# Other instruction orders at the stage boundaries and in both attentions of a fused transformer kernel, one layer norm in place of two, and an earlier clearing of the routing buffer

## The chip, the cores and the metric

The kernel runs on one core of one Trainium2 chip. The core has five engines that each run an instruction stream of their own, in order: TensorE (PE), VectorE (DVE), ScalarE (ACT), GpSimd (POOL) and SyncE (SP), which here only issues DMAs. The metric is the device time of one execution in microseconds (us). Three executions of the kernel before took 1510.08, 1510.13 and 1505.93 us; the median is 1510.08 us.

## What is computed

x is 16 items of 112 rows of 256 numbers; each item has a context of 375 rows of 128 numbers. All is float32.

```
x = x + cross_attention(norm(x), ctx, Wq, Wkv, Wo)        # 16 heads of 16
x = x + moe(norm(x), router, w1, b1, w2, b2)              # 8 experts, top 2, gelu
x = norm(norm(x)) * ln1_g + ln1_b                         # norm() by the caller, then ln1
x = x + mha(x, x, a1_*)                                   # self attention, 16 heads of 32, masked after the softmax
x = norm(x) * ln2_g + ln2_b
x = x + mha(x, ctx, a2_*)                                 # cross attention, 16 heads of 32
x = x + moe_dense(norm(x), Wg, w1, w2)                    # one relu feed-forward and the two gate weights

mha(x, y):  xn, yn = norm(x)*lnx, norm(y)*lny
            o   = softmax(xn wq (yn wk)^T / sqrt(32)) (yn wv)
            out = x + o li1 + li1_b
            return out + gelu((norm(out)*ln3) li2 + li2_b) li3 + li3_b
```

The two norms in a row are norms of the same rows: the second sees mean 0 and variance var/(var+eps).

## The kernel before

The stages follow each other, and each is a loop over the 16 items, software-pipelined so that steps of neighbouring items interleave:

- a0, first cross attention (0 to 357 us), with the router of the mixture of experts inside: the function `assign_slots` gives each token a row in a DRAM buffer slots_x that has a region for each expert, and `scatter` writes the normed rows there by indirect DMA. `route_vector` then works out which expert each tile of 128 rows has, and where each token's result will be. `zero_tails` clears the 128 rows behind each expert's last one, so that a last tile reads zeros there.
- MoE (366 to 511 us): 35 tiles of 128 rows, five in a loop body, each loaded from slots_x, transposed (L890), multiplied by its expert's weights (L915, L937) and stored to slots_y. SP issues the loads, and in front of the first loop body the weights of the stage behind (`load_a1`).
- a1, self attention (534 to 773 us). For each item POOL gathers its two expert results from slots_y, DVE adds them (`combine`), and three norms follow: nA and nB, the two norms in a row, then POOL's `Residual.affine` (gain, bias, the residual for later), then nC. ACT scales the transposed rows; PE makes queries, keys and values, scores, transposes of the probabilities (L1116), the values product (L1135) and the output projection (L1226); nD norms the result, and PE transposes it (L285, "h") for the feed-forward.
- f1, feed-forward in four groups of four items (773 to 879 us): eight `up` steps of two matmuls, four instructions in the trace, each (L1387; two of the next group's stand ahead) and four `down` steps (L1408) per group.
- a2, second cross attention (880 to 1273 us), with norms nE, nF and nG; heads in eight pairs, whose scores (L342), row maxima (DVE L349), exponentials (ACT L358), transposes (L373, in thirds 0 to 11, copied by DVE L388 or ACT L386) and value products (L401) interleave with the keys (L420), values (L432) and queries (L414) of the same and the next item.
- f2 (1273 to 1385 us), the last router (statistics, transposes, logits L1728, to 1397 us), and f3 (1397 to 1507 us).

The engines synchronize by counters on semaphores, each step waiting for a named count. What order the steps have on an engine is written out by hand in one function per stage and engine, such as `a1_tensor` and `a1_vector`; `pipelined` calls it for each item with the loop's first and last items written out. A step with `it + 3` works three items ahead, one with `it - 1` one behind. A norm is three steps on two engines: `statistics` on DVE (L249, L258), `power` on POOL (L264, L269), `apply` on DVE (L277).

In the attentions PE writes many small results into three PSUM banks in turn. A `Ring` lists these jobs in PE's order; `place` makes PE wait until the job three places earlier has been copied out:

```
ring1 = Ring(li=(-1, u_xo, 1), q0=(1, u_q, 1), t0=(0, u_pt, 1), q1=(1, u_q, 2), t1=(0, u_pt, 2),
             k=(1, u_k, 1), h=(-1, u_htv, 1), t2=(0, u_pt, 3), t3=(0, u_pt, 4), r=(0, u_rv, 1),
             v=(1, u_v, 1), x=(2, u_xtv, 1))
```

## Time and profile before

| of the profiled execution | |
|---|---|
| its time, span in the profile | 1508.82 us, 1506.9 us |
| PE busy | 1364.2 us, 91% |
| DVE busy | 889.0 us, 59% |
| ACT busy | 731.4 us, 49% |
| POOL busy | 399.5 us, 27% |
| instructions | 38154 |
| TensorE clock granted, mean | 0.964 of full speed |
| largest PE group, transposes L373 | 246.1 us, 1536 of 284 ns |

PE is busy for nine tenths of the span. Busy times of the other engines matter only where PE waits for them. The granted clock is given as a share of full speed (2.4 GHz): 0.50 is the lower of its two levels, 1.2 GHz, at which a row of matmuls takes longer. A stage's figures are read from its own stretch, since the stages have different limits. In a timeline row the bracket at the end is how long the engine had sat idle before the row, and what ended it.

### The profile page before, as it was taken

To read this page: it belongs to the slowest core of one execution; us is meant where nothing else is said; L and a number is where in the kernel's file an instruction comes from. 1 tells how busy PE (TensorE), PEld (TensorE's weight loads), DVE (VectorE), ACT (ScalarE), POOL (GpSimd) and SP (SyncE) were. 2 spreads that over 40 slices of the span, in tenths; PEclk is the share of its full clock that TensorE was granted. 3 is DMA by queue.
4 is the path that set the end of the run, shared out by engine and by line. 5 is a ranking of instruction groups with operands and counts; after the bars stand their busy time and mean duration, and the time that the engine had idled before them with its cause. 6 is when DMAs were issued, how large, how long until landed. Compare 5 with 4: busy or idle time off the path is not lost.

```text
span 1506.9 us, 38154 instructions
## 1 busy us (share of the span) xinstructions
PE 1364.2 (91%) x11646; PEld 1018.7 (68%) x11647; DVE 889.0 (59%) x2446; ACT 731.4 (49%) x2345; POOL 399.5 (27%) x932
## 2 busy tenths in 40 slices
PE   6999999994999568888989989999999998998999
PEld 4767676763899456766757667777677775675666
DVE  4889998984222267787620148788878874123201
ACT  3666666661344146666631246666666665211211
POOL 0112222211000267777410113343333432001000
PEclk9999999995999879999989999999999999999899
DMA  3111111135122100000400000000000000000000
GB/s 103 45 46 50 50 31 50 50 99 190 61 70 71 43 19 20 18 12 18 154 1 6 4 8 12 7 10 5 10 7 8 10 0 2 1 1 1 13 12 25
DMA packets 42771, 50.62 MB, mean 34 GB/s; under 512 B 4704, under 2 KB 36176, under 8 KB 42576
## 3 DMA queue, kind: packets, MB, share of 16 engines
q1 hardware_dynamic: 39056, 41.89, 9.0%
q0 software_dynamic: 3072, 7.34, 1.6%
q8 instruction: 38, 0.62, 0.2%
q10 hardware_dynamic: 576, 0.52, 0.1%
q14 instruction: 29, 0.24, 0.1%
HBM read 37.69 MB, written 12.06 MB: 33 GB/s over the span
## 4 chain that ended last, share of the span: by engine, by line
PE 37%; issue 34%; POOL 17%; DVE 8%; DMA 1%; ACT 1%; POOLq 1%; SPq 1%; DVEq 0%; ACTq 0%
PE psum L1408 7%; PE psum L1387 7%; PE psum L937 4%; PE psum L915 4%; PE psum L373 3%; PE psum L342 3%; DVE nmax L349 2%; POOL junk L226 2%; DVE work L388 2%; PE psum L420 2%; POOL arena L1053 2%; POOL work L1021 1%; POOL arena L1056 1%; PE psum L432 1%; POOL arena L1061 1%
## 5 line engine op out<-in xcount | busy, mean ns | idle before, releaser
L358 ACT ACTIVATE wa<-psum,nmax 112x375 f32<-112x375 f32 x512 | 286.2, 571 | 196.7 <-DVE nmax L349 178.6
L349 DVE TENSOR_REDUCE nmax<-psum 112x2 f32<-112x750 f32 x256 | 227.4, 929 | 41.7 <-PE psum L342 39.9
L373 PE MATMUL psum<-const,wa 112*125 112x112 f32 x1536 | 246.1, 284 | 3.5 <-DVE work L490 0.5
L373 PEld LDWEIGHTS psum<-const,wa 112*125 112x125 f32 x1536 | 201.2, 190 | 34.9 <-issue 22.9
L388 DVE COPY work<-psum 125x448 f32<-125x448 f32 x256 | 156.7, 614 | 5.1 <-PE psum L373 5.0
L342 PE MATMUL psum<-work 32*112 32x375 f32 x1024 | 120.4, 524 | 6.7 <-issue 3.6
L226 POOL TENSOR_TENSOR junk<-const 1x1 f32<-1x1 f32 x256 | 49.6, 194 | 286.4 <-DMA slots_y<-work 153.5
L401 PEld LDWEIGHTS psum<-work 125*32 125x32 f32 x3072 | 70.3, 110 | 70.3 <-issue 55.3
L1408 PE MATMUL psum<-arena 128*112 128x256 f32 x512 | 113.2, 380 | 0.8 <-ACT arena L1397 0.6
L1408 PEld LDWEIGHTS psum<-arena 128*112 128x112 f32 x512 | 90.0, 177 | 22.9 <-issue 2.3
L358 ACT ACTIVATION_READ_ACCUMULATOR wa<-psum,nmax (+1 forms) x512 | 103.7, 202 | 0.0
L401 PE MATMUL psum<-work 125*32 125x112 f32 x3072 | 101.5, 265 | 2.2 <-DVE work L388 1.7
L1399 ACT ACTIVATE arena<-psum,cols 128x448 f32<-128x448 f32 x64 | 39.9, 633 | 127.6 <-PE psum L1408 85.8
L1387 PE MATMUL psum<-arena 128*128 128x448 f32 (+1 forms) x256 | 101.7, 551 | 0.0
L285 PE MATMUL psum<-const,work 112*128 112x112 f32 x288 | 50.4, 276 | 53.6 <-DVE work L277 41.7
L1109 ACT ACTIVATE work<-psum,nmax 112x112 f32<-112x112 f32 x256 | 86.1, 388 | 21.8 <-DVE nmax L1100 21.8
L386 ACT ACTIVATE work<-psum 125x448 f32<-125x448 f32 x128 | 69.8, 545 | 45.6 <-PE psum L373 44.4
L1071 ACT ACTIVATE work<-psum,cols 128x112 f32<-128x112 f32 (+1 forms) x112 | 46.0, 473 | 72.9 <-PE psum L285 57.7
L285 PEld LDWEIGHTS psum<-const,work 112*128 112x128 f32 x288 | 31.1, 145 | 72.3 <-issue 51.1
L1387 PEld LDWEIGHTS psum<-arena 128*128 128x128 f32 x256 | 49.0, 195 | 43.6 <-issue 42.6
L1198 PE MATMUL psum<-work,wa 128*128 128x112 f32 x512 | 70.2, 289 | 2.8 <-ACT work L1071 1.5
L342 PEld LDWEIGHTS psum<-work 32*112 32x112 f32 x1024 | 40.3, 171 | 46.9 <-issue 31.8
(232 smaller groups left out, 2529.9 us busy)
## 6 DMA issues: line engine op xcount, KB each, us to landing
work<-slots_x SPq DMA_DIRECT2D x35, 128.0 KB, 2.0
slots_y<-work SPq DMA_DIRECT2D x35, 128.0 KB, 1.7
arena<-in_w1e SPq DMA_DIRECT2D x16, 256.0 KB, 2.7
arena<-in_w2e SPq DMA_DIRECT2D x16, 256.0 KB, 3.2
work<-in_ctxT SPq DMA_DIRECT2D x16, 187.5 KB, 2.4
work<-in_ctx SPq DMA_DIRECT2D x16, 187.5 KB
wa<-in_a_li SPq DMA_DIRECT2D x2, 1024.0 KB, 8.1
arena<-in_a_li SPq DMA_DIRECT2D x2, 1024.0 KB, 8.8
```

Of the source, the lines that this page charges most:

```text
L226: ge.tensor_tensor(junk2[:, word("gpsimd")], k["eps"][0:1, :], k["eps"][0:1, :], ALU.add)
L285: ins = te.transpose(bank[:, cb * rows_:(cb + 1) * rows_], src[:, cb * P:(cb + 1) * P], ident[0:rows_, 0:rows_])
L342: ins = te.matmul(psS[0:S, r, 0:L], self.Q[32 * r:32 * r + 32, way * self.chunks + c, :], self.KT[32 * r:32 * r + 32, c, :], start=True, s ...
L349: ve.tensor_reduce(nmax[:, 2 * p:2 * p + 2], psS[0:S, r:r + 2, 0:L], AX.X, ALU.max, negate=True).then_inc(self.mx.sem, 1)
L358: ae.activation(self.Pr[:, 2 * (p % 4) + i, :], psS[0:S, r, 0:L], ACT.Exp, bias=nmax[:, 2 * p + i:2 * p + i + 1], accum_out=sums[:, bass.d ...
L373: ins = te.transpose(bank[0:LK, i * S:(i + 1) * S], self.Pr[:, 4 * (g % 2) + r, kb * LK:(kb + 1) * LK], ident[0:S, 0:S])
L388: ve.tensor_copy(dst, of).then_inc(self.ptv.sem, 1)
L401: ins = te.matmul(psO[32 * r:32 * r + 32, c * S:(c + 1) * S], self.V[:, way * self.chunks + c, kb, 32 * r:32 * r + 32], self.PT[:, g % 2, ...
L1109: ae.activation(Pr1[:, r, c_, :], psS[0:S, r, c_ * S:(c_ + 1) * S], ACT.Exp, bias=nmax[:, 4 * r + c_:4 * r + c_ + 1], accum_out=sums[:, ba ...
L1198: ins = te.matmul(bank[:, i * S:(i + 1) * S], w[:, cb, XH(g)], x[:, cb, :], start=cb == 0, stop=cb == CB - 1)
L1387: ins = te.matmul(psS[:, f % 4, 0:GS], self.w1[:, cb, XH(f)], hT[:, cb, bass.ds(g * GS, GS)], start=cb == 0, stop=cb == CB - 1)
L1408: ins = te.matmul(psT[0:S, q % 2, 0:C], hid[:, f, q * S:(q + 1) * S], self.w2[:, f, :], start=f == 0, stop=f == FB - 1)
```

## The change

Seven parts:

1. Between a0 and MoE. The last rows of `next_slot` are copied when item 13 has its slots, not after item 15, so that clearing the tails (now 352 rows each, eight DMAs, all on SP) can start earlier; POOL's scatter of item 14 waits for it. `assign_slots` of item 14 stands behind the router's norm of item 15 on DVE. The second half of `route_vector` is a step of its own (`route_tokens`) behind the third tile's expert weights, and `load_a1` stands on SP behind the load of the fifth tile instead of in front of the fourth's.
2. ACT activates a dummy word with Gelu before MoE and with Exp before a1 and a2, which loads the function table there.
3. nA and nB become one norm: the variance is multiplied by 1 + eps and eps squared is added before the power -0.5. nA's statistics, power and apply and the buffer y0 go.
4. The front of a1 is written out: the gathers of items 0 and 1 go out at once into two buffers, and the norms' steps come in an order of their own.
5. a1's steps are in another order: on PE the transpose h follows t2 and t3; POOL, DVE and ACT get matching orders, with two items ahead instead of three or four on DVE and POOL.
6. Feed-forward `up` steps of the first group stand among the last items' steps of the stage before: five of f1 in a1, five of f2 in a2, three of f3 between the last router steps. In f2's last group the router's steps stand between the `down` steps.
7. All of a2's order, on PE, ACT and DVE, with a rearranged `ring2`.

The diff, cut:

```diff
                 ge.wait_ge(*self.c_mv(b))
-                ge.tensor_tensor(self.veps, self.mv[:, :, 1], k["eps"][0:r, :].broadcast_to([r, n]),
-                                 ALU.add).then_inc(self.c_rs.sem, 1)
+                if self.twice:
+                    pool_gate()
+                    ge.tensor_scalar(self.veps, self.mv[:, :, 1], 1.0 + EPS, EPS * EPS, ALU.mult,
+                                     ALU.add).then_inc(self.c_rs.sem, 1)
+                else:
...
             ve.wait_ge(*c_rank(b))
             step(1, ve.tensor_tensor(pos0, bank[0:S, 0:E], next_slot, ALU.add))
             step(2, ve.tensor_tensor(next_slot, bank[0:S, E:2 * E], next_slot, ALU.add))
+            if is_item(b, B - 1 - LATE):
+                ve.tensor_copy(tail[:, :], next_slot[0:1, :]).then_inc(c_tl.sem, 1)
...
         def scatter(b):
             ge.wait_ge(*c_slot(b, 5))
             ge.wait_ge(*c_xs(b))
+            if is_item(b, B - LATE):
+                ge.wait_ge(*c_tails(0))
             pool_gate()
...
-                if g == 2 and has(it - 2):
+                if g == 2 and has(it - 2) and not is_item(it, B):
                     assign_slots(it - 2, ring0.bank("rank"))
...
                         ve.wait_ge(*c_xs(it - 2))
                     nr.apply(it - 1, X[:, it - 1, :], xr)
+                if g == 3 and is_item(it, B):
+                    assign_slots(it - 2, ring0.bank("rank"))
...
             if c_slot.due(B - 1):
                 ve.wait_ge(*c_slot(B - 1))
-            ve.tensor_copy(tail[:, :], next_slot[0:1, :]).then_inc(c_tl.sem, 1)
...
 
+        def route_tokens():
...
-        def zero_tails(eng, experts):
+        def zero_tails(eng):
+
+
             eng.wait_ge(*c_tl(0))
-            for e in experts:
-                at = eng.value_load(tail[0:1, e:e + 1], min_val=0, max_val=E * ROOM - P)
-                eng.dma_start(slots_x[bass.ds(at, P), :], zeros[:, 0, :]).then_inc(c_tails.sem, 16)
+            n = LATE * S + P
+            for e in range(E):
+                at = eng.value_load(tail[0:1, e:e + 1], min_val=0, max_val=E * ROOM - n)
+                eng.dma_start(slots_x[bass.ds(at, n), :].rearrange("(p r) c -> p r c", r=4),
+                              zeros[0:n // 4, 0:4, :]).then_inc(c_tails.sem, 16)
 
...
-            if is_first(it):
-                load_a1()
             for u in range(R):
                 j, r, turn_ = tile_of(it, u, -3)
                 if has(turn_, TILES // R):
                     m_load(j, r, turn_)
+                if is_first(it) and u == 1:
+                    load_a1()
...
+        def early_up1(it, which, f):
+
+            if is_item(it, which):
+                if f < 4:
+                    te.wait_ge(*u_e(B - 1, 4 * f + 4))
+                f_1.up(0, f)
+
+        def early_act1(it, which, f):
...
             if has(it):
                 u_scores(it)
             if has(it - 1):
                 li1(it - 1, ring1.place("li", it - 1))
+            early_up1(it, B, 4)
             if has(it + 1):
                 u_qproj(it + 1, 0, ring1.place("q0", it + 1))
             if has(it):
                 u_transpose(it, 0, ring1.place("t0", it))
+            early_up1(it, B - 1, 0)
             if has(it + 1):
                 u_qproj(it + 1, 1, ring1.place("q1", it + 1))
             if has(it):
                 u_transpose(it, 1, ring1.place("t1", it))
+            early_up1(it, B - 1, 1)
...
+        def a1_front_gpsimd():
+            gather(0)
+            gather(1)
+            nB.power(0)
+            r1.affine(0)
+            nC.power(0)
+            nB.power(1)
+            r1.bias(0)
+            r1.affine(1)
+            gather(2)
+
...
+        ring2 = Ring(t9=(-1, *x2.third(9)), q1=(0, x2.q, 2), t10=(-1, *x2.third(10)), t11=(-1, *x2.third(11)),
+                     v1=(0, x2.v, 2), h=(-2, v_htv, 1), r=(-1, x2.rv, 1), k2=(0, x2.kt, 3), t0=(0, *x2.third(0)),
+                     v2=(0, x2.v, 3), t1=(0, *x2.third(1)), v3=(0, x2.v, 4), k3=(0, x2.kt, 4), ctx=(1, x2.ctx, 1),
+                     t2=(0, *x2.third(2)), t3=(0, *x2.third(3)), out=(-1, v_xo, 1), t4=(0, *x2.third(4)),
+                     t5=(0, *x2.third(5)), x=(1, x2.xtv, 1), k0=(1, x2.kt, 1), t6=(0, *x2.third(6)), v0=(1, x2.v, 1),
+                     t7=(0, *x2.third(7)), q0=(1, x2.q, 1), k1=(1, x2.kt, 2), t8=(0, *x2.third(8)))
...
+            if has(it):
+                copy_values2(it, 1, ring2.bank("v1"))
+            if later(it + 1):
+                rows2_statistics(it + 1)
+            if has(it):
+                x2.row_max(it, 2)
+            if later(it + 1):
+                rows2_apply(it + 1)
+            if has(it):
+                x2.row_max(it, 3)
+                copy_third(x2, ring2, it, 0)
+                copy_values2(it, 2, ring2.bank("v2"))
...
+                if has(g, GROUPS):
+                    f_2.down(g, q)
+                if q == 0 and has(g - 1, GROUPS):
+                    transpose_g(g * GB - 1)
+                    logits_g(g * GB - 2)
+                if q == 2 and has(g - 1, GROUPS):
+                    logits_g(g * GB - 1)
+                if last and q > 0:
+                    transpose_g(g * GB + q - 1)
+                if last and q > 1:
+                    logits_g(g * GB + q - 2)
...
-                zero_tails(eng, range(1, E, 2))
                 route_scalar()
+                table(ACT.Gelu)
                 pipelined(eng, moe_scalar, TILES // R, ahead=1)
+                table(ACT.Exp)
                 pipelined(eng, a1_scalar, B, ahead=2, behind=1)
                 pipelined(eng, f1_scalar, GROUPS, ahead=1, peel=1)
+                table(ACT.Exp)
                 pipelined(eng, a2_scalar, B, ahead=1, behind=2)
                 pipelined(eng, f2_scalar, GROUPS, ahead=1, behind=1)
...
-                pipelined(eng, a1_vector, B, ahead=3, behind=1)
+                a1_front_vector()
+                pipelined(eng, a1_vector, B, ahead=2, behind=1, peel=3)
```

`nB` is now made with `twice=True`. The functions a2_tensor, a2_scalar and a2_vector, loops over four quarters of an item before, are straight lists of the same steps in the new order; the last piece but one above is from a2_vector.

Three places in the instruction streams. Lines of the changed kernel are further down by 11 to 94 (L1116 is L1159, L1387 is L1481, L277 is L293, L349 is L365). First PE at the end of a1, items 14 and 15 (L1135 values, L1094 scores, L1226 output projection, L285 transposes). Before:

```order
L1226 MATMUL psum<-wa,work 112x256 x4
L1116 MATMUL psum<-const,work 112x112 x8
L285 MATMUL psum<-const,work 128x112 x2
L1116 MATMUL psum<-const,work 112x112 x8
L285 MATMUL psum<-const,work 128x112 x4
L1135 MATMUL psum<-work 32x112 x16
L1226 MATMUL psum<-wa,work 112x256 x4
L285 MATMUL psum<-const,work 128x112 x2
L1387 MATMUL psum<-arena,wa 128x448 x20
L1408 MATMUL psum<-wa,arena 112x256 x32
```

and after:

```order
L1269 MATMUL psum<-wa,work 112x256 x4
L1159 MATMUL psum<-const,work 112x112 x4
L1481 MATMUL psum<-arena,wa 128x448 x2
L1159 MATMUL psum<-const,work 112x112 x4
L1481 MATMUL psum<-arena,wa 128x448 x2
L1159 MATMUL psum<-const,work 112x112 x8
L1481 MATMUL psum<-arena,wa 128x448 x2
L301 MATMUL psum<-const,work 128x112 x6
L1178 MATMUL psum<-work 32x112 x16
L1481 MATMUL psum<-arena,wa 128x448 x2
L1269 MATMUL psum<-wa,work 112x256 x4
L1481 MATMUL psum<-arena,wa 128x448 x2
```

Behind these the changed kernel has the last h (L301 x2) and then the other five `up` steps (L1481 x10). The first five (L1481 x2 each) have moved up among the transposes L1159 and next to the last output projection L1269, and an h (part of L301 x6) has moved behind the transposes.

Then POOL between MoE and a1, from the first gather on (the DMA rows are gathers, [waits ...] names the semaphore that a row waits for; combine is DVE's addition). Before:

```order
L1021 DMA work<-slots_y,idx_b 112x256 x2
L264 TENSOR_TENSOR nA_stat<-nA_stat,const 112x1 [waits n0_mv]
L269 TENSOR_TENSOR nA_stat<-nA_stat,const 112x1 [waits n0_rs]
L226 TENSOR_TENSOR junk<-const 1x1 [waits combine]
L1017 COPY idx_b<-idx 112x2
L226 TENSOR_TENSOR junk<-const 1x1 [waits idx_b]
L1021 DMA work<-slots_y,idx_b 112x256 x2
L264 TENSOR_TENSOR nB_stat<-nB_stat,const 112x1 [waits nr_mv]
L269 TENSOR_TENSOR nB_stat<-nB_stat,const 112x1 [waits nr_rs]
L1050 TENSOR_TENSOR work<-work,first 112x256 [waits nr_xh,rows]
L226 TENSOR_TENSOR junk<-const 1x1 [waits r1_xa]
L1053 TENSOR_TENSOR arena<-work,first 112x256
```

and after:

```order
L1049 DMA work<-slots_y,idx 112x256 [waits m_st3,m_st2,m_st4,m_st1,m_st0]
L1049 DMA work<-slots_y,idx 112x256
L231 TENSOR_TENSOR junk<-const 1x1
L1055 COPY idx_b<-idx 112x2
L231 TENSOR_TENSOR junk<-const 1x1 [waits idx_b]
L1059 DMA work<-slots_y,idx_b 112x256 x2
L231 TENSOR_TENSOR junk<-const 1x1 [waits nr_mv]
L277 ISA
L277 TENSOR_SCALAR nB_stat<-nB_stat 112x1
L285 TENSOR_TENSOR nB_stat<-nB_stat,const 112x1 [waits nr_rs]
L1089 TENSOR_TENSOR work<-work,first 112x256 [waits nr_xh,rows]
L231 TENSOR_TENSOR junk<-const 1x1 [waits r1_xa]
```

The second gather no longer stands behind nA's power and the wait for combine, and nB's power is the first norm step.

Last DVE in the loop body of a2 (L1466 copies values, L249 to L277 are norm nE of the next item, whose power POOL works out between L258 and L277; L349 row maxima of scores 2 and 3; L388 the copies of thirds 0 and 1). Before:

```order
L1466 COPY work<-psum 125x384
L277 TENSOR_SCALAR work<-work,nX_stat 125x128 x3
L223 MEMSET junk 1x1
L249 BN_STATS nE_stat<-arena 112x6
L223 MEMSET junk 1x1
L258 BN_AGGR nE_stat<-nE_stat 112x2
L277 TENSOR_SCALAR wa<-arena,nE_stat 112x256
L349 TENSOR_REDUCE nmax<-psum 112x2 x2
L388 COPY work<-psum 125x448
L1466 COPY work<-psum 125x384
```

and after:

```order
L293 TENSOR_SCALAR work<-work,nX_stat 125x128 x3
L1560 COPY work<-psum 125x384
L228 MEMSET junk 1x1
L260 BN_STATS nE_stat<-arena 112x6
L228 MEMSET junk 1x1
L269 BN_AGGR nE_stat<-nE_stat 112x2
L365 TENSOR_REDUCE nmax<-psum 112x2
L293 TENSOR_SCALAR wa<-arena,nE_stat 112x256
L365 TENSOR_REDUCE nmax<-psum 112x2
L404 COPY work<-psum 125x448
L1560 COPY work<-psum 125x384
```

One row maximum now stands between nE's aggregate (L269) and its apply (L293); besides, the values copy (v1) and the applies of the context's norm nX have changed places.

## Rows read from the trace of the kernel before

**Rows 1.** Timeline of PE at the first MoE tiles: start, us, instruction, idle before

```profile
371.74 1.95 PE L915 MATMUL psum<-work,arena 128*128 128x128 f32 x16
379.03 0.69 PE L890 MATMUL psum<-const,work 128*128 128x128 f32 x2 [5.35 <-DMA work<-slots_x]
379.51 3.62 PE L915 MATMUL psum<-work,arena 128*128 128x128 f32 x16
382.93 2.85 PE L937 MATMUL psum<-arena,work 128*128 x8
```

**Rows 2.** Timeline of DVE, last slots of a0 and the norm behind

```profile
347.35 0.17 DVE L583 TENSOR_TENSOR LG<-psum,LG 112x8 f32<-112x8 f32 x1
...
348.32 0.42 DVE L249 BATCH_NORM_STATS2 nr_stat<-X 112x6 f32<-112x256 f32 x1
```

**Rows 3.** Timeline of SP's queue: half of the tail clearing

```profile
358.35 3.76 SPq L849 DMA_DIRECT2D slots_x<-arena  x4
```

**Rows 4.** Timeline of PE at the front of a1

```profile
534.47 0.60 PE L285 MATMUL psum<-const,work 112*128 112x112 f32 x2 [23.72 <-DVE work L277]
...
544.78 1.05 PE L1094 MATMUL psum<-work 32*112 32x112 f32 x32
```

**Rows 5.** Timeline of ACT: function table before a1's first exponentials

```profile
546.84 1.28 ACT L1109 ACT_TABLE_LOAD   x1
```

**Rows 6.** Values product of three items of a1, PE's timeline

```profile
573.30 0.54 PE L1135 MATMUL psum<-work 112*32 112x112 f32 x13
...
728.48 0.45 PE L1135 MATMUL psum<-work 112*32 112x112 f32 x9 [0.17 <-issue]
...
741.12 0.40 PE L1135 MATMUL psum<-work 112*32 112x112 f32 x8
```

**Rows 7.** Busy us of PE, PEld, DVE, ACT, POOL in 11 items of a1

```profile
575.00:728.50 153.50, 136.20 (x1403) 104.93 (x1397) 123.58 (x361) 99.54 (x448) 114.45 (x256) 1.00 0.13 43
```

**Rows 8.** Waits of PE in the same stretch: total us, times, longest

```profile
PE psum L285 <- DVE work L277: 12.7, 22, 0.9
```

**Rows 9.** DVE's applies of nC and nA in the same stretch, by form

```profile
L277 DVE TENSOR_SCALAR work<-arena,nC_stat 112x256 f32 x11 | 9.7, 881 | 0.8
...
L277 DVE TENSOR_SCALAR work<-X,nA_stat 112x256 f32 x11 | 4.4, 403 | 0.0
```

**Rows 10.** Waits of PE from 755 to 775 us, end of a1

```profile
PE psum L285 <- DVE work L277: 4.2, 2, 2.7
PE psum L1116 <- ACT work L1109: 1.7, 2, 0.9
```

**Rows 11.** Timeline of PE at the end of a1 and start of f1

```profile
766.75 3.73 PE L1226 MATMUL psum<-wa,work 128*112 128x256 f32 x8 [0.89 <-DVE work L1168]
...
773.41 16.91 PE L1387 MATMUL psum<-arena,wa 128*128 128x448 f32 x40
```

**Rows 12.** Busy us of the engines in 900 to 1258 us, a2

```profile
900.00:1258.00 358.00, 345.14 (x3637) 256.48 (x3636) 287.72 (x739) 233.34 (x689) 126.11 (x296) 1.00 0.03 7
```

**Rows 13.** Waits of PE in the same stretch of a2

```profile
PE psum L432 <- DVE work L388: 11.2, 14, 0.8
```

**Rows 14.** Timeline of PE at the end of a2

```profile
1263.11 0.78 PE L401 MATMUL psum<-work 125*32 125x112 f32 x24 [1.66 <-DVE work L388]
...
1268.47 1.95 PE L1226 MATMUL psum<-arena,work 128*112 128x256 f32 x8 [0.90 <-DVE work L466]
1273.13 0.38 PE L285 MATMUL psum<-const,wa 112*128 112x112 f32 x2 [2.71 <-DVE wa L277]
1273.35 15.21 PE L1387 MATMUL psum<-arena 128*128 128x448 f32 x40
```

**Rows 15.** Waits of PE from 1385 to 1400 us, last router

```profile
PE psum L1728 <- DVE wa L1717: 3.7, 4, 0.9
```

**Rows 16.** Timeline of PE: f2's last `down` and f3's first `up` steps

```profile
1381.09 3.69 PE L1408 MATMUL psum<-arena 128*112 128x256 f32 x16
...
1396.65 17.95 PE L1387 MATMUL psum<-arena 128*128 128x448 f32 x40
```

More of the change, by code:

```diff
@@ L73, in is_first, with is_item @@
     return isinstance(item, int) and item == 0
+def is_item(item, which):
+    return isinstance(item, int) and item == which
 class Turns:
@@ L118 @@
 IDLE = TILES - B * S * TOP // P
+LATE = 2
 SLOTS = E * ROOM + IDLE * P
@@ L1427, in scalar_ahead @@
                 for f in range(2):
-                    if has(g + 1, GROUPS):
+                    if has(g + 1, GROUPS) and not (is_first(g + 1) and f < self.early):
                         self.act(g + 1, f)
```

488 lines of the change are left out of this document (300 added, 188 removed).

## The prediction

> **What bounds the kernel now.** The page gives PE 91% of the span, so nearly all the kernel can lose is what PE waits and what it does at half clock, 9% together. I therefore read PE's waits stage by stage, then PE's timeline wherever they pile up, and the other engines only for what PE waited for.
>
> In a1, eleven items take from 573.30 to 728.48 [rows 6], 14.11 us each, with PE busy 136.20 of 153.50 us [rows 7], or 12.5 an item. Its main wait is for the applies of norms on DVE ahead of the h transpose: 12.7 us in 22 waits [rows 8]. The next item, for which nothing is gathered ahead any more, takes 741.12 - 728.48 = 12.64 us [rows 6]: PE's own work sets that one. In a2 PE is busy 345.14 of 358 us [rows 12]; 11.2 of the other 12.9 us are one wait an item, values L432 behind a transpose's copy [rows 13]. The rest stands at the seams. Between MoE and a1 PE is idle for 23.72 us [rows 4]. At the first MoE tiles it waits for a load and runs at half clock [rows 1]. At the ends of a1 and a2 and at the last router it waits for norms [rows 10, 14, 15].
>
> **The change part by part.** Savings are in us of PE's path, which sets the end.
>
> *a0 to MoE, 9.5.* The load of tile 3 ends a wait of 5.35 us [rows 1]. It was issued behind a1's weights; now it stands in front of them, and the wait goes. The three-tile stall also costs clock: the tile behind it takes 3.62 + 2.85 us, where L915 takes 1.95 at full clock [rows 1]. If L937's share is in proportion (2.85 x 1.95 / 3.62 = 1.5), half clock costs 3.0; L937 overlaps its neighbours, so I take 2.6. The slots of item 14 leave the path of the last norm: 348.32 - 347.35 = 1.0 [rows 2]. Clearing the tails, four issues in 3.76 us on SP and as many on ACT [rows 3], leaves the path before the first load; the load also waited for the end of DVE's routing, so I count only 1.2. Sum 10.15, less 0.65 because tile 5's load now follows a1's weights. Bounds: 0, if the clock stays low and the wait moves to tile 5; 11.
>
> *Front of a1, 4.5.* PE's first transpose comes at 534.47 and the first scores at 544.78 [rows 4]. Without nA and with two gathers at once the transpose can come 8 us sooner. But the third gather now stands behind the affine steps of item 1 on POOL, and its combine heads DVE's list for the first item, before the queries' copies. Following DVE's list by hand I get 2.2 us for the first scores. The function table's 1.28 us lies between the first maxima and exponentials [rows 5]; it moves to where ACT idles, 1.2. One norm fewer in the first items: 1.1. Bounds 2 and 9.
>
> *a1's items, 15.* nA takes about 1.05 us of DVE an item away and 0.85 of POOL (its apply alone is 4.4 / 11 = 0.40 [rows 9], the rest statistics). DVE falls from 123.58 / 11 = 11.2 us an item [rows 7] to about 10.2 busy. More important is the place: h now stands behind t2 and t3 on PE, 1.1 us of matmuls for nD's chain to hide under. I expect 12.8 an item, 0.3 over PE's busy time. 14.11 - 12.8 = 1.3 on eleven items is 14.4, and 0.6 more for the first. Bounds 0 and 17.
>
> *a1 to f1, 9.* Half of the ten first `up` steps, L1387 x40 in 16.91 us [rows 11], moves into PE's waits of the last two items. A step is 15.21 / 10 = 1.52 us at full clock, if f1's cost what f2's do [rows 14]. There is room: 4.2 + 0.89 us of waits on the norms and the division [rows 10, 11] and two short ones on the last exponentials. With PE kept busy, the half-clock price of L1226 (3.73 against 1.95 in a2 [rows 11, 14]) and of the ups (16.91 - 15.21) goes too: 1.8 + 1.7. 5.5 of waits and 3.5 of clock make 9. Bounds 6 and 10.
>
> *f1 to a2: 0.* The table load there already lies under PE's work.
>
> *a2's items, 10.* v3 waits in the ring for the copy of third 0, 0.8 us in 14 items [rows 13]. DVE makes that copy behind the row maxima 2 and 3, and these stood behind nE's apply, which waits for POOL's power. Now one maximum fills that wait, so the copy comes earlier by nearly a microsecond. Walking through the new ring, every bank is free 0.1 to 0.8 us before PE wants it. That is thin, so I give 1.2 of the 11.2 back. Bounds 0 and 11.5.
>
> *a2 to f2, 5.5.* Waits of 1.66, 0.90 and 2.71 and a short one [rows 14], in all 6.0; five ups of 1.52 = 7.6 us fill all but 0.5 (the last norm's chain is the longest). Bounds 4 and 7.
>
> *Last router and f3, 8.* Before: from the last `down`'s end, 1381.09 + 3.69 = 1384.8, to the first `up` at 1396.65 lie 11.9 us [rows 16], with 3.7 of waits for copies [rows 15], one for the last norm and PE's own steps in it. Half clock adds 17.95 - 15.21 = 2.7 for the ups [rows 14, 16]: 14.6. After: three applies each about 0.95 late, a static copy 0.7, the PE steps themselves 3.4 at full clock, 7.0 in all. 14.6 - 7.0 = 7.6, and 0.4 for the ups placed between the last steps. Bounds 5 and 10.
>
> Sum: 9.5 + 4.5 + 15 + 9 + 0 + 10 + 5.5 + 8 = 61.5. The profiled execution took 1508.82, 1.3 below the median of the runs. 1508.8 - 61.5 = 1447.3 for a profiled run, **1448.5** for a median.
>
> **Table load and rule.** The row shows 1.28 us for the load alone [rows 5]; the sum above goes by it. The Trainium skill ("ScalarE: Activation LUTs", section "What ACT_TABLE_LOAD costs") gives about 1.28 us for the load and 1.38 for a drain, 2.66 per switch. By it the front of a1 would save 1.4 more and the sum would be 62.9. ACT's timeline shows no separate drain, so I don't use it.
>
> **The rivals.**
>
> *a1 keeps its period.* With nA gone and POOL's list changed, applies on DVE and affines on POOL may collide: nC's apply takes 881 ns, nA's, the same operation on the same size, 403 [rows 9]. Something already doubles one DVE instruction an item. POOL's busy share is 114.45 / 153.5 = 75% [rows 7] and its list is serial with DVE's. Were three or four more DVE instructions doubled, 0.4 each, and h to wait for them, 1.3 us an item would be lost again: 15 less, 1463.5. The Trainium skill ("SBUF — State Buffer", section "Who interferes with whom") says that VectorE and GpSimd share a port pair, which one of them holds for a whole instruction; that is such a mechanism, and nC's 881 ns agrees with it. Against it: only that one form of the norms shows it, and the new order has fewer instructions to collide.
>
> *a2 keeps its period.* The wait for third 0's copy becomes one for ACT: the copy of keys 2 now stands before numerators 2 and 3. It would eat the 10: 1458.5. The hand schedule speaks against it, its thin margins for it. Both together: 1473.5.
>
> *The front of a1 gives all it can*, 4.5 more: 1444.
>
> *Slower.* The fixed order of a2 makes PE wait for ACT in each item, because a late copy of keys 2 delays eight exponentials, and with them the transposes. To use up the other 51.5 us it must make an item 51.5 / 15 = 3.4 us longer than now; that is where it decides. ACT is busy 233.34 of 358 us, 65% [rows 12]; of an item of 24.6 us (the stage's 393 by 16) it idles 8.6, and 3.4 of these would have to fall on PE's path. At 5 us an item the time is 1448.5 + 10 + 75 = 1533.5. I see no such chain.
>
> *It does not do what it says.* The clearing grows to 8 x 352 KB and runs at the end of a0, while item 13's scatter is under way; if it holds that and the last scatters up for as long as the load gained, the first part gives nothing, 1458, like the a2 rival.
>
> **How the numbers follow.** Forecast as summed (within 6 us of 1448.5) 0.56; a1 keeps its period 0.13; a2 keeps its period, or the first part gives nothing, 0.15; two of them 0.06; front in full 0.06; slower 0.02; no effect 0.02. The forecast's own range is 1442 to 1455. For 8 in 10 I go from 1436, the sum with upper bounds in three seams, to 1472, just short of the double case; the 0.56, the 0.06 below and most of the single rivals are inside. A difference of less than 0.3%, 4.5 us, can't be told from none here. All cases but the last two are faster: 0.96, within 0.3% 0.02, slower 0.02.
>
> **What would show it.** Tile 3's transpose of MoE without a wait, and L915 at 1.95 us by the third tile. Reckoned from MoE's end, a1's first transpose 8 us sooner and its first scores only 2, held up by the copy of the queries. a1's items 12.8 us apart, with h's wait on DVE under 0.2 us each. a2's items 0.7 us closer together, L432's wait gone. Five ups among the transposes at the end of a1 and a2 at full clock, and no granted clock of 0.5 at 1.39 ms. The prediction is wrong at its largest term if the values products of a1 stay 14 us apart, or if a2's ring waits reappear under ACT's name.

## The result and the profile after

Four executions of the changed kernel took 1441.28 to 1444.5 us, median 1441.98; the kernel before took 1509.48 (median of four). The ratio is 0.9557, 95% interval 0.9545 to 0.9569: 67.5 us less, where 61.5 were forecast. The page of the changed kernel: busy us and share of the span for each engine, and the granted clock in 40 slices.

```profile
span 1439.4 us, 37957 instructions
...
PE 1342.1 (93%) x11646; PEld 1015.9 (71%) x11647; DVE 871.4 (61%) x2366; ACT 728.1 (51%) x2348; POOL 389.6 (27%) x913
...
PEclk9999999996899969999999999999999999999999
```

PE's busy time fell by 22 us and its idle time by 45 (span 1506.9 to 1439.4). Its instructions are as many as before; what is less in "busy" is half clock and waits too short to be listed.

The same marks in both timelines of PE (us) divide the 67.5 us. "First down" is the first L1408 (now L1502) row of a feed-forward, "ctx" the context's transposes of an item in a2 (L1471, now L1565).

| stretch | before | after | change | forecast |
|---|---|---|---|---|
| start to first MoE transpose | 366.34 | 366.42 | +0.1 | |
| to the end of MoE | 144.42 | 135.71 | -8.7 | -9.5 with the row above |
| to a1's first values product | 49.23 | 44.19 | -5.0 | -4.5 |
| to its thirteenth | 168.49 | 155.75 | -12.7 | -15 |
| to f1's first down | 61.68 | 50.98 | -10.7 | -9 |
| to a2's first ctx | 90.03 | 90.03 | 0 | 0 |
| to its sixteenth | 350.12 | 327.72 | -22.4 | -10 |
| to f2's first down | 58.09 | 55.62 | -2.5 | -5.5 |
| to the end | 218.54 | 212.98 | -5.6 | -8 |

The sum was nearly right because a2's items gave twice their term and the other terms together gave 6 us less than theirs. That these errors offset each other is luck.

Timeline of PE at the first MoE tiles, changed kernel (start, us, line, operation, count):

```profile
366.42 0.66 PE L920 MATMUL psum<-const,work 128*128 128x128 f32 x2 [11.87 <-DMA work<-slots_x]
...
371.31 1.95 PE L945 MATMUL psum<-work,arena 128*128 128x128 f32 x16
...
373.52 1.95 PE L945 MATMUL psum<-work,arena 128*128 128x128 f32 x16
375.30 1.89 PE L967 MATMUL psum<-arena,work 128*128 x8
```

The 5.35 us wait of [rows 1] is gone, and from the second tile on L945 takes 1.95 and L967 1.89 us, at full clock (1.00 granted in 371.3 to 380 us). But the first transpose is no sooner than before, though PE's last router step ends 1.5 us sooner. A wait of DVE in 345 to 367 us (total, times, longest) and a row of POOL say why:

```profile
DVE idx_b L607 <- DMA slots_x<-wa,idx_b: 2.8, 1, 2.8
```

```profile
350.04 0.18 POOL L231 TENSOR_TENSOR junk<-const 1x1 f32<-1x1 f32 x1 [1.78 <-DMA slots_x<-arena]
```

The last slots wait for the scatter of item 14 to have read its indices, and that scatter (POOL's next step) had waited for the clearing of the tails, whose transfers write slots_x from arena.

Timeline of PE at the front of a1, changed kernel:

```profile
517.59 0.60 PE L301 MATMUL psum<-const,work 112*128 112x112 f32 x2 [15.46 <-DVE work L293]
...
528.53 3.75 PE L1216 MATMUL psum<-wa,work 128*112 128x512 f32 x4 [2.85 <-DVE work L1256]
533.59 0.61 PE L301 MATMUL psum<-const,work 112*128 112x112 f32 x2 [1.30 <-DVE work L293]
534.12 1.85 PE L1137 MATMUL psum<-work 32*112 32x112 f32 x32
```

From MoE's end (502.13) the first transpose comes after 15.5 us instead of 23.7, the first scores (534.12) after 32.0 instead of 34.0 [rows 4]. In between PE waits 2.85 us for the queries' copy and 1.30 for item 1's norm. As followed, 8 us sooner and then only 2.

### The profile page after: what moved, and what is told of

It is laid out like the page before. It is cut to its first block, busy times and chain, and to the rows that moved or that the text cites. A ratio compares the mean times of both kernels' runs of the same rounds, so it can differ in the third digit from the quotient of the medians.

```text
span 1439.4 us, 37957 instructions
## 1 busy us (share of the span) xinstructions
PE 1342.1 (93%) x11646; PEld 1015.9 (71%) x11647; DVE 871.4 (61%) x2366; ACT 728.1 (51%) x2348; POOL 389.6 (27%) x913
## 4 chain that ended last, share of the span: by engine, by line
PE 66%; issue 12%; DVE 9%; POOL 8%; ACT 2%; DMA 2%; SPq 1%; DVEq 0%; POOLq 0%; ACTq 0%
PE psum L1502 11%; PE psum L1481 9%; PE psum L389 9%; PE psum L358 6%; PE psum L436 5%; PE psum L945 4%; PE psum L967 4%; PE psum L417 4%; PE psum L448 4%; PE psum L430 3%; DVE nmax L365 2%; DVE work L404 2%; PE psum L301 2%; PE psum L1269 2%; ACT work L1152 2%
## 5 line engine op out<-in xcount | busy, mean ns | idle before, releaser
L365 DVE TENSOR_REDUCE nmax<-psum 112x2 f32<-112x750 f32 x256 | 229.7, 934 | 43.7 <-PE psum L358 40.9
L389 PE MATMUL psum<-const,wa 112*125 112x112 f32 x1536 | 239.7, 283 | 5.3 <-DVE work L404 3.1
L389 PEld LDWEIGHTS psum<-const,wa 112*125 112x125 f32 x1536 | 204.1, 190 | 41.7 <-issue 17.9
L1502 PE MATMUL psum<-arena 128*112 128x256 f32 x512 | 115.1, 384 | 0.8 <-ACT arena L1491 0.6
L1502 PEld LDWEIGHTS psum<-arena 128*112 128x112 f32 x512 | 91.0, 179 | 23.3 <-issue 2.3
L1481 PE MATMUL psum<-arena 128*128 128x448 f32 (+1 forms) x256 | 101.3, 545 | 0.0
L443 ACT ACTIVATE work<-psum 128x375 f32<-128x375 f32 x96 | 46.4, 483 | 65.7 <-PE psum L436 64.0
L301 PE MATMUL psum<-const,work 112*128 112x112 f32 x288 | 49.9, 274 | 30.6 <-DVE work L293 18.0
L1481 PEld LDWEIGHTS psum<-arena 128*128 128x128 f32 x256 | 47.9, 192 | 40.8 <-issue 39.8
L1114 ACT ACTIVATE work<-psum,cols 128x112 f32<-128x112 f32 (+1 forms) x112 | 46.4, 476 | 53.8 <-PE psum L301 40.1
L945 PE MATMUL psum<-work,arena 128*128 128x128 f32 x560 | 69.5, 278 | 0.0
```

Source lines behind the costliest of these rows:

```text
L301: ins = te.transpose(bank[:, cb * rows_:(cb + 1) * rows_], src[:, cb * P:(cb + 1) * P], ident[0:rows_, 0:rows_])
L365: ve.tensor_reduce(nmax[:, 2 * p:2 * p + 2], psS[0:S, r:r + 2, 0:L], AX.X, ALU.max, negate=True).then_inc(self.mx.sem, 1)
L389: ins = te.transpose(bank[0:LK, i * S:(i + 1) * S], self.Pr[:, 4 * (g % 2) + r, kb * LK:(kb + 1) * LK], ident[0:S, 0:S])
L945: ins = te.matmul(psH[:, r, fb * P:(fb + 1) * P], w1r[:, r, cb, fb * P:(fb + 1) * P], xgT[:, r, cb, :], start=cb == 0, stop=cb == CB - 1)
L1481: ins = te.matmul(psS[:, f % 4, 0:GS], self.w1[:, cb, XH(f)], hT[:, cb, bass.ds(g * GS, GS)], start=cb == 0, stop=cb == CB - 1)
L1502: ins = te.matmul(psT[0:S, q % 2, 0:C], hid[:, f, q * S:(q + 1) * S], self.w2[:, f, :], start=f == 0, stop=f == FB - 1)
```

## Experiments

All times are medians. Each kernel ran beside the kernel before on the same chip; where two variants are compared I use stretches of their profiles, since the kernel before itself moved from 1503.5 to 1509.5 us between sessions. In rows of busy times (x...) is the number of instructions, and the last three numbers are the granted clock, the busy share of the DMA engines and GB/s.

### Parts alone, in the kernel before

b_fold makes one norm of two in a1 and nothing else: nB's statistics take nA's place, its power and apply stay.

```diff
                 ve.wait_ge(*c_cmb(it + 3))
-                nA.statistics(it + 3, X[:, it + 3, :])
+                nB.statistics(it + 3, X[:, it + 3, :])
...
-                nA.apply(it + 3, X[:, it + 3, :], y0)
...
-                nB.statistics(it + 3, y0)
...
-                nB.apply(it + 3, y0, xb1)
+                nB.apply(it + 3, X[:, it + 3, :], xb1)
...
-                nA.power(it + 3)
```

> The kernel before with one norm for two in a1 and nothing else: nB's three steps stay where they were, nA's are gone. Theory (it is the place of the h transpose behind t2 and t3 that frees a1): h's wait for DVE stays, items stay at 13.8 to 14.1 us against 14.11, the time falls by 1 to 4 us. Rival (DVE and POOL were too full, nA's 1 us of work is what was in the way): items at 13.0 to 13.3 us, as in the changed kernel (13.02), the time falls by 11 to 15 us.

The expectation says that nB's steps stay where they were; in the kernel that ran, nB's statistics stand earlier, at nA's place. The kernel with them left at their own place is f_place below.

1490.75 against 1506.5 us, ratio 0.9895 (0.9879 to 0.9912): 15.8 us less. Busy us of PE, PEld, DVE, ACT, POOL over eleven of a1's items, b_fold and then the changed kernel:

```profile
566.24:708.89 142.65, 135.75 (x1453) 105.96 (x1453) 116.85 (x307) 99.82 (x452) 108.95 (x249) 1.00 0.13 44
```

```profile
558.61:702.07 143.46, 135.80 (x1454) 107.82 (x1454) 109.19 (x306) 101.14 (x452) 107.65 (x251) 1.00 0.15 48
```

142.65 / 11 = 12.97 us an item, and 143.46 / 11 = 13.04 in the changed kernel. The old order with one norm is as fast as the new order with one norm. The front too: from MoE's end the first scores come after 31.4 us and the first values product after 43.9, in the changed kernel after 32.0 and 44.2. Of my theory nothing was left: the gain needs no new order. The rival held, and the runs of the next section say what in nA's 1 us of work it was. Whether the new order with both norms would also be faster is not shown. Of the 15.8 us, 1.6 are in a2 (348.5 us from the first to the sixteenth ctx for 350.1), where b_fold leaves every step as it was; no run says why.

b_a2 puts in a2's new order alone (ring2, a2_tensor, a2_scalar, a2_vector of the changed kernel, without early steps).

> The kernel before with the new order of a2 on PE, ACT and DVE and its ring, without early up steps, and nothing else. The stage came out 1.62 us an item shorter where the prediction had 0.7. Theory 1 (all of it is a2's order, the rest being ring waits too short to be listed): an item 22.5 us, the time falls by 20 to 23 us. Theory 2 (half of it comes from elsewhere, such as earlier stages that leave ACT's table, DMAs or the clock in another state): the time falls by 9 to 12 us.

1488.69 us, ratio 0.9886 (0.9866 to 0.9905): 17.8 less, at 22.42 us an item (mean of thirteen, from the third ctx to the sixteenth), the changed kernel's 22.45. Theory 1 held for the items; the total missed its 20 to 23. It is less than 22 because the seam behind a2 got longer, 63.7 us from the last ctx to f2's first down against 58.1: in that profile the `up` steps took 16.91 us instead of 15.21, and the last output projection 3.73 instead of 1.95, with 0.74 of the clock granted in 1230 to 1250 us, where the kernel before had 1.00 at this place. Part of that comes and goes without a2's order: the same seam takes 59.3 to 61.1 us in b_fold, b_load and the three f_ kernels, whose a2 is the old one, and 58.1 in the kernel before. Against these six kernels b_a2's seam is 2.6 to 5.6 us longer.

b_load issues a1's weights behind tile 5's load.

```diff
-            if is_first(it):
-                load_a1()
             for u in range(R):
...
+                if is_first(it) and u == 1:
+                    load_a1()
```

> The kernel before with load_a1 issued behind the fifth tile's load, and nothing else. Theory: tile 3's wait of 5.35 us goes and with it 2.6 us of half clock, less 0.65: the time falls by 7 to 8.7 us, the first MoE transpose stays near 366.3. Rival (the clock stays low, or the wait moves to tile 5): it falls by under 5 us.

1501.09 us, ratio 0.9958 (0.9942 to 0.9975): 5.4 less. The whole missed the 7 to 8.7 us of the theory, the MoE stage itself met them: it went from 144.42 to 137.32 us, 7.1 less. Behind a2, where nothing was changed, this profile has the `up` steps at 18.07 us instead of 15.21 and gives 2.9 back.

### What one norm for two took away

Three kernels put one thing each back into b_fold: idle work on DVE, idle work on POOL, and the late place of the statistics.

f_dve, in a1_vector:

```diff
+                ve.tensor_scalar(y0, X[:, it + 3, :], 1.0, 0.0, ALU.mult, ALU.add)
...
+                ve.bn_stats(spare[:, 0:6], X[:, it + 3, :])
+                ve.bn_stats(spare[:, 6:12], X[:, it + 3, 0:32])
```

f_pool, at the head of a1_gpsimd:

```diff
+                ge.tensor_tensor(spare[:, 0:1], k["eps"][0:S, :], k["eps"][0:S, :], ALU.add)
+                ge.tensor_tensor(spare[:, 1:2], k["eps"][0:S, :], k["powm"][0:S, :], ALU.pow)
```

f_place, in a1_vector, from behind the first row maximum to behind the second mask:

```diff
                 ve.wait_ge(*c_cmb(it + 3))
-                nB.statistics(it + 3, X[:, it + 3, :])
...
                 u_mask(it, 1, ring1.bank("t1"))
+            if has(it + 3):
+                nB.statistics(it + 3, X[:, it + 3, :])
```

> The kernel before with one norm for two (b_fold, 12.97 us an item in a1), plus idle work on DVE alone: a 112x256 tensor_scalar where nA's apply was and two bn_stats where nB's statistics were, into buffers that nobody reads, some 1 us an item. Theory 1 (what nA cost was DVE's time, which delayed the applies and copies that PE waits for): items back at 13.6 to 14.1 us, 8 to 16 us slower than b_fold. Theory 2 (it was POOL's time or the chain of the two norms): items stay below 13.3 us, under 4 us slower.

> b_fold plus idle work on POOL alone: a 112x1 add and a 112x1 power, as nA's, at the head of POOL's list, waiting for nothing, some 0.75 us an item. Theory (POOL's list was the bound through the collisions with DVE): items at 13.5 to 14.1 us. Rival (POOL has room, 1.4 us idle an item more in b_fold than before): items stay at 13.0 to 13.2 us.

> b_fold with the one norm's statistics at their late place (behind the second mask), as nB's were before, so that the work of nA is gone but the chain to affine and nC starts as late as before. Theory (the chain was the cause: nB's power, affine and nC came too late): items at 13.6 to 14.1 us. Rival (the work): items stay at 13.0 to 13.2 us, within 3 us of b_fold.

| kernel | us an item in a1 | median | ratio (interval) |
|---|---|---|---|
| before | 14.11 | 1506.26 | |
| b_fold | 12.97 | 1490.75 | 0.9895 (0.9879 to 0.9912) |
| f_dve | 13.43 | 1494.09 | 0.9938 (0.9914 to 0.9961) |
| f_pool | 12.96 | 1487.93 | 0.9904 (0.9873 to 0.9935) |
| f_place | 13.72 | 1497.99 | 0.9944 (0.9924 to 0.9965) |

POOL's work costs nothing. DVE's costs 0.46 us an item, between the theories. The late place costs 0.75. Together 1.21, of 1.14 to be explained: the larger part was the place of the statistics, and with it the start of the chain behind them, the smaller part DVE's time. PE's waits in f_place, ten items (total us, times, longest):

```profile
PE psum L290 <- POOL work L1156: 4.9, 10, 0.5
PE psum L290 <- DVE work L282: 4.7, 9, 0.5
```

The late statistics hold up nB's power on POOL; POOL's spread of the reciprocals (L1156) stands behind it, and PE's transposes of these wait for the spread, a wait that the kernel before did not show under that name. In b_fold it lists 2.0 us in 11 items.

### a2's items

a_max2 is the changed kernel with one DVE swap undone.

```diff
                 rows2_statistics(it + 1)
-            if has(it):
-                x2.row_max(it, 2)
-            if later(it + 1):
                 rows2_apply(it + 1)
             if has(it):
+                x2.row_max(it, 2)
                 x2.row_max(it, 3)
```

> The changed kernel with row maximum 2 of a2 back behind nE's apply on DVE, as before. Theory (the wait for POOL's power in front of the maxima made third 0's copy late, and v3 waited for it): 0.8 to 1.1 us an item come back, the time rises by 11 to 16 us. Rival (PE's own new order and ring give the slack, DVE's swap is not needed): it rises by 0 to 3 us.

1454.98 us, 13.0 above the changed kernel, which ran in another session; of this, 10.2 lie in a2, from the first ctx to the sixteenth (337.9 against 327.7 us). An item takes 23.11 us against 22.45. The wait is back where it was, PE's timeline:

```profile
971.57 0.59 PE L389 MATMUL psum<-const,wa 112*125 112x112 f32 x4
972.55 0.92 PE L448 MATMUL psum<-arena,work 128*125 128x128 f32 x6 [0.40 <-DVE work L404]
```

So the mechanism was right, and with 0.66 us an item smaller than the 0.8 to 1.1 expected. The wait is listed with 0.4 us and costs 0.66: four transposes, after which the next row starts 0.43 us later where nothing waits, here hold 972.55 - 971.57 = 0.98, and the row behind the wait takes 0.92 instead of 0.83. The kernel before, one item of its a2, shows the same for three waits:

```profile
1022.98 0.59 PE L373 MATMUL psum<-const,wa 112*125 112x112 f32 x4
1023.55 1.15 PE L414 MATMUL psum<-work,arena 128*128 128x112 f32 x8
...
1028.67 0.60 PE L373 MATMUL psum<-const,wa 112*125 112x112 f32 x4
1029.33 0.92 PE L432 MATMUL psum<-arena,work 128*125 128x128 f32 x6
...
1034.65 0.59 PE L373 MATMUL psum<-const,wa 112*125 112x112 f32 x4
1036.05 0.92 PE L432 MATMUL psum<-arena,work 128*125 128x128 f32 x6 [0.81 <-DVE work L388]
```

Only the last carries a bracket. It holds PE 1.40 - 0.43 = 0.97 us, not 0.81; the other two, 0.57 and 0.66 from row to row, hold 0.14 and 0.23 without one. With the slower row behind each (1.15 for 1.06, 0.92 for 0.83 twice) the three cost 1.6 us. The changed kernel at one of these places and one whole item:

```profile
955.26 0.59 PE L389 MATMUL psum<-const,wa 112*125 112x112 f32 x4
955.69 1.06 PE L430 MATMUL psum<-work,arena 128*128 128x112 f32 x8
```

```profile
945.85:968.35 22.50, 22.50 (x244) 17.41 (x243) 19.77 (x52) 15.38 (x48) 9.09 (x21) 1.00 0.03 9
```

0.43 from row to row, and PE busy for 22.50 of 22.50 us, where the kernel before has 23.16 of 24.10:

```profile
1011.90:1036.00 24.10, 23.16 (x243) 17.20 (x243) 19.41 (x52) 15.62 (x48) 8.93 (x22) 1.00 0.03 8
```

### The early up steps

a_early0 is the changed kernel without early steps in all three seams (early=0, and the calls of up and act in them left out).

> The changed kernel with no up steps among the last items of a1 and a2 and none between the last router steps; all three feed-forwards start as before. Theory (the ups fill the seams' waits): the time rises by 11 to 16 us, a1 to f1 by 8 to 10, a2 to f2 by 2 to 4, f3 by 1 to 3. Rival (much of the seams' gain, 10.7 + 2.5 + 5.5 us, comes from the new orders): it rises by under 7 us.

1465.3 us, 23.3 above the changed kernel, more than the theory's 11 to 16. By the marks: a1 to f1 10.3 more (61.23), a2 to f2 10.1 more (65.73), f2 and f3 3.6 more. The middle one was expected to be 2 to 4. PE's timeline there without early steps, and with them:

```profile
1214.93 3.08 PE L389 MATMUL psum<-const,wa 112*125 112x112 f32 x12
...
1221.82 3.72 PE L1269 MATMUL psum<-arena,work 128*112 128x256 f32 x8 [0.89 <-DVE work L482]
1228.26 0.61 PE L301 MATMUL psum<-const,wa 112*128 112x112 f32 x2 [2.72 <-DVE wa L293]
1228.66 17.80 PE L1479 MATMUL psum<-arena 128*128 128x448 f32 x40
```

```profile
1202.51 0.69 PE L389 MATMUL psum<-const,wa 112*125 112x112 f32 x4 [1.49 <-DVE work L404]
1203.88 1.35 PE L417 MATMUL psum<-work 125*32 125x112 f32 x24 [0.68 <-issue]
1205.16 2.61 PE L1481 MATMUL psum<-arena 128*128 128x448 f32 x4
...
1213.95 1.90 PE L1269 MATMUL psum<-arena,work 128*112 128x256 f32 x8
...
1218.89 7.69 PE L1481 MATMUL psum<-arena 128*128 128x448 f32 x20
```

Without them the last transposes, the output projection (3.72 us for 1.90) and the first seven of the 40 `up` matmuls (17.80 us for all, for 15.2) run at half clock: 0.50 is granted from 1214 to 1232 us, behind waits of 1.49 and 0.68. With them the same two waits come, but PE has an `up` at 1205.16; the granted clock is 0.69 in 1202.5 to 1208 us and 1.00 behind that, and two rows are slow (1.35 us for 0.78, and 2.61 for four matmuls that take 1.68 later).

### The router, the tails and the front

a_router swaps DVE's apply of the router's norm with the add of the next down; a_best puts the static copy and the logits' copy ahead of the add too, and has a_gather2's edit.

```diff
+                    if last and f > FB:
+                        router_apply(g * GB + f - FB - 1)
+                    if last and f > FB + 1:
+                        copy_g_static(g * GB + f - FB - 2)
+                    if last and f > FB + 2:
+                        copy_logits_g(g * GB + f - FB - 3)
                     f_2.add(g, f - FB)
-                    if last and f > FB:
-                        router_apply(g * GB + f - FB - 1)
```

> The changed kernel with one swap on DVE in f2's last group: the apply of the router's norm stands ahead of the add of the next down step instead of behind it. Theory (three transposes wait 1.5 to 1.8 us each because the apply stands behind an add that waits for a down of 3.7 us): the waits go and the time falls by 4 to 5 us. Rival (the apply waits for POOL's power, or the late clock eats it): it falls by under 1.5 us.

> The changed kernel with two edits: the third gather of a1's front ahead of item 0's bias and item 1's affine (as in a_gather2), and in f2's last group DVE's apply of the router's norm, the static copy and the copy of the logits all ahead of the next add. Theory (in a_router the transposes still waited 1.3 to 1.6 us for the static copy of the item before, which stood behind the add): the three waits, 5.2 us in the changed kernel, fall under 1 us in all, and from f2's first down to the end it is 4 to 5 us shorter than the 213.0 us of the changed kernel; the whole is 4 to 7 us faster than it. Rival (the transposes then wait for another copy or the norm's chain): under 1.5 us.

a_router took 1442.28 us, a_best 1439.8 (ratio to before 0.9563, 0.9546 to 0.9581): neither can be told from the changed kernel, and both theories missed. From f2's first down to the end the changed kernel has 213.0 us, a_router 212.4 and a_best 212.0. PE's waits in the last router, changed kernel and a_best (L301 transposes, L1874 is the static copy, L1890 that of the logits, L1885 the logits, L1728 before):

```profile
PE psum L301 <- DVE wa L1874: 5.2, 3, 1.8
```

```profile
PE psum L301 <- DVE wa L1874: 3.2, 3, 1.6
PE psum L1885 <- DVE LG L1890: 0.7, 1, 0.7
```

The apply was not the cause, as a_router's waits of 1.3 to 1.6 us showed, and the copies that a_best moved were so only in part: 5.2 us became 3.9. The trace of a_best shows what the first of its waits is for:

```profile
1313.62 0.42 DVE L1857 TENSOR_TENSOR X<-psum,arena 112x256 f32<-112x256 f32 x1 [1.52 <-PE psum L1502]
1314.70 0.38 DVE L1874 COPY wa<-psum 128x224 f32<-128x224 f32 x1
1315.22 0.38 PE L301 MATMUL psum<-const,wa 112*128 112x112 f32 x2 [1.64 <-DVE wa L1874]
```

The copy at 1314.70 is that of item 11, the last item of the group before. It comes from f2_vector's other list, the steps for the group before, which a_best left behind the add (1313.62, item 13) and its statistics. The second copy (1319.50) waits for item 11's logits on PE, which stand behind a `down`, and the third (1329.34) stands behind the apply of the last item's norm, which waits 1.00 us for POOL's power. So the three waits have three causes. That moving these steps would take them away is not shown.

a_tails has the clearing as before, late, on two queues, 128 rows each.

> The changed kernel with the clearing of the tails as before: 128 rows each, after all items have their slots, half on SP and half on ACT. Theory (item 14's scatter, late by its wait for the early clearing, costs DVE 2.8 us, which eats what the early clearing saves): DVE's wait goes, the clearing is back on the path, the first MoE transpose and the time stay within 1.5 us of the changed kernel. Rival (the early clearing saves its 3.8 us of issues): 2 to 4 us slower.

1438.76 us (1437.53 to 1447.5), ratio 0.9581 (0.9546 to 0.9616), no difference to the changed kernel that can be told. The scatter's wait on DVE is 0.4 us instead of 2.8:

```profile
349.55 0.17 DVE L605 CAST idx_b<-LG 112x2 uint32<-112x2 f32 x1 [0.38 <-DMA slots_x<-wa,idx_b]
```

From the router's last step on PE (347.83) to the first MoE transpose (359.52) it takes 11.7 us, in the changed kernel 12.4 (354.03 to 366.42), in the kernel before 10.8. In the five other variants of the changed kernel, whose code is the same here, it is 11.3 to 13.0, so that 11.7 and 12.4 can't be told apart. That these marks lie 6 to 7 us earlier is not the edit: in this execution PE had full clock in 10 to 35 us, where the changed kernel's was granted 0.86 (f_dve, with the stage as before, also had full clock and has the mark at 359.43). The early clearing saves nothing, as the theory said: with it the stretch is longer than before in every profile. To take the tails one item earlier still (LATE = 3, item 13's scatter waiting for them) is no way out in this order of steps: the engines then wait for each other in a circle, and the kernel never ends.

a_gather2 puts the third gather of a1's front ahead of item 0's bias and item 1's affine.

> The changed kernel with the third gather of a1's front ahead of item 0's bias and item 1's affine on POOL. Theory (the combine of item 2 heads DVE's list, so that the copy of the queries and PE's value projection, 2.85 us, wait for it): first scores 2 to 3 us sooner. Rival (item 1's affine, 3 us later, holds up its norm, which the first scores' neighbours need): 0 to 2 us slower.

1440.41 us, ratio 0.9571 (0.9543 to 0.9598). The first scores come 29.5 us after MoE's end instead of 32.0, as expected: the wait for the queries' copy falls from 2.85 to 0.30 us, and that for item 1's norm, which also lies ahead of the scores, grows from 1.30 to 3.08. But the first values product comes only 0.3 us sooner, 43.9 for 44.2. The stretch between the two marks took 12.20 us in the changed kernel and 14.41 here, with the same steps (the second number of each row is its length):

```profile
534.12:546.32 12.20, 10.79 (x92) 8.83 (x91) 8.91 (x22) 8.41 (x39) 8.54 (x20) 0.85 0.07 21
```

```profile
533.06:547.47 14.41, 13.34 (x91) 11.29 (x90) 8.64 (x22) 8.50 (x39) 9.03 (x23) 0.66 0.07 18
```

The granted clock is 0.85 there and 0.66 here. a_tails, without this edit, has 14.15 us at 0.68, and its first values product comes after 46.4. So at a like clock the edit is worth the whole 2.5 us, and in this profile the clock took 2.2 of them back. The theory held; what the rival expected is there, a longer wait for item 1's norm, but it didn't make the kernel slower.

## Why the prediction held, and where it did not

The sum, the sign and the range were right; two of its steps were not, and three terms were sized wrong beyond the bounds that I gave each: a2's items (22.4, bounds 0 and 11.5), a2 to f2 (2.5, bounds 4 and 7) and a1 to f1 (10.7, bounds 6 and 10).

**a0 to MoE.** The load's term held: 7.1 us in b_load, of 7.3 (5.35 + 2.6 - 0.65). "Leaves the path" for slots and tails, 2.2 us, failed. What SP waited for ahead of the first MoE load, in the kernel before and in the changed one:

```profile
SPq L880 <- DMA slots_x<-arena: 1.2, 1, 1.2
```

```profile
SPq L2074 <- DVE junk L843: 14.3, 1, 14.3
```

Before, the clearing held the load 1.2 us longer than the routing did, to 364.15 us. Now the routing on DVE is last, at 364.36: its 2.8 us behind item 14's scatter take what the early clearing could give. I had costed the clearing only as a mishap in a rival; the question to ask was who waits behind the scatter. The 1.0 for the slots didn't come either: a_tails, without the early clearing, has its first transpose at 359.52, and f_dve, with the old stage and the same full clock in 10 to 35 us, at 359.43. Why not is open.

**Front of a1.** 5.0 for 4.5, and the two first marks came as followed. The credit was wrong, though: b_fold, with the old front, has the same 44 us, and its first scores come no later. One norm less gives all of it, the new front nothing on top that can be seen; the first values product comes 44.2 to 46.4 us behind MoE's end in the profiles that share the changed kernel's front, so that a microsecond here can't be told. The table load's 1.2 can't be isolated: b_fold still loads it at the old place, for 1.28 us right ahead of its first exponentials, and reaches the first values product no later.

**a1's items.** 12.7 for 15, and the step "more important is the place: h now stands behind t2 and t3" failed. The norm alone gives 1.14 us an item and PE's new order nothing on top. I had priced nA as DVE and POOL time. The larger part was the chain: nB's statistics could start where nA's had stood. The wait of [rows 8] is gone, but an item takes 13.04 us and not 12.8. PE's waits that are left, 6.5 us in these eleven items, are for other steps than h:

```profile
PE psum L1159 <- DVE work L1256: 4.1, 11, 0.4
PE psum L301 <- POOL work L1194: 2.4, 11, 0.2
```

The first is for the copy of the queries, the second for the spread of the reciprocals.

The rival of colliding DVE and POOL instructions did not come: nC's apply fell from 881 [rows 9] to 479 ns, and POOL's idle work in f_pool cost nothing. The Trainium skill ("SBUF — State Buffer", section "Who interferes with whom") would have VectorE and GpSimd block each other at a shared port pair; 881 and 479 ns for one instruction agree with such a thing. So does the kernel before, where it starts with POOL's affine:

```profile
600.29 0.88 DVE L277 TENSOR_SCALAR work<-arena,nC_stat 112x256 f32 x1
600.29 0.73 POOL L1050 TENSOR_TENSOR work<-work,first 112x256 f32<-112x256 f32 x1
```

But no run here shows that PE ever waited for it, and in b_fold, with its 12.97 us an item, the apply still takes 881 ns.

**a2's items.** 22.4 for 10. The mechanism (a maximum in the wait for nE's power, so that third 0's copy is early) is shown by a_max2, for 0.66 of the 1.6 us an item; the rest is the order on the three engines together, which I did not take apart. The term was sized by the listed waits of [rows 13], 11.2 us. Waits that held PE 0.14 and 0.23 us are not listed at all, and a listed one costs PE more than its bracket; [rows 12] hid this, since such bits count there as busy. The 1.2 given back for thin margins were not needed.

**The seams.** a1 to f1, 10.7 for 9, was as reasoned, and a_early0 shows that the ups do it (10.3). a2 to f2, 2.5 for 5.5: I took the old seam as the base. With a2's new order and no early ups it is 63.7 us (b_a2) and 65.7 (a_early0), at half clock for part of it, where kernels with the old order have 58.1 to 61.1; the ups take off 10.1. The last router, 5.6 for 8: three waits of 1.7 us instead of 0.95, each behind another step of DVE's list, as the trace of a_best shows.

By parts: 15.8 (one norm) + 17.8 (a2's order) + 5.4 (load) + 23.3 (ups, in the changed kernel) = 62.3 of the 67.5 us. The four are from three sessions and hold steps of the clock of 2 to 3 us, so what remains is not a part of its own.

## What to carry to other kernels

Size the gain of a smoother order from the distance between the starts of rows that should follow each other at once, not from the listed waits: where waits are short and many, the list held about half here (0.8 of 1.6 us an item of a2). When work goes from an in-order engine, ask first which later step can now start in its place; this was worth more than the freed time. An early start of a shared buffer's clearing is worth nothing if the next writer waits for it.

## What the runs showed of the hardware

The granted clock differs between edits that have nothing to do with the place, and between executions: of ten executions of the kernel before in one session, one had a mean clock of 0.962 and took 1512.15 us, one 0.968 and 1501.87. f2's first ten ups took 15.21 us in the kernel before and 18.07 in b_load, with the same waits ahead of them, since the first eight of its 40 matmuls ran at half clock (0.50 granted in 1264 to 1270 us); 10 to 35 us ran at full clock in a_tails' profile and at a mean of 0.86 in that of the changed kernel. These steps of 2 to 6 us are as large as several edits here, so a part's gain has to be read from its own stretch, and with the granted clock of that stretch beside it, as a_gather2 shows.
